# An embedding-gather and interaction tower: the first stage reordered, weight slices evicted in pairs, one-hot operands made early

### Which function is being tuned?

```python
e = stack([tbl_f[ids[:, f]] for f in range(26)], axis=1)     # 512 x 26 x 32, float32
x1 = einsum('bik,bjk,hij->bhk', e, e, W1) + b1               # 128 outputs
x2 = einsum('bik,bjk,hij->bhk', x1, e, W2) + b2              # 128 outputs
z = sum(concat([x1, x2], axis=1), axis=-1)                   # 512 x 256
h = concat([z, dense_ctx], axis=1)                           # 512 x 272
h = relu(h @ W_top1 + b_top1)                                # 512
h = relu(h @ W_top2 + b_top2)                                # 256
y = h @ W_top3                                               # 512 x 1
```

### Which lines change?

- Both block-diagonal operands have their own memory, and VectorE clears them, one ahead of everything, the other after the one-hot operands; before, ScalarE cleared the first and VectorE the second, late.
- The one-hot operands of all four tiles are made at the start; the look-ups of tiles 1 to 3 stand in and behind the F slices, and none stands between the `turns` of tile 0.
- F slices are written to two banks and evicted two at a time; the products of tile 0 come earlier on VectorE, and the sums into `wsym` later, beside the `turns` of tile 0.
- ScalarE alone evicts `WT`.
- `dense_part` of the next tile stands ahead of `y_sums`.
- `Wt2` is loaded behind the last look-up; some tiles share memory.

The number, the order and the places of the gathers on GpSimd are as before, and so is the order of `rows_to_columns` and `products` of tiles 1 to 3.

```diff
-        e_diag = [sb("e_diag", [P, STEPS, QUADS, COLS])[:, :, :, :],
-                  region1[:, STEPS * PAIRS:STEPS * PAIRS + DIAG].rearrange(
-                      "p (s q j) -> p s q j", j=COLS, q=QUADS)]
+        e_diag = [sb(f"e_diag{n}", [P, STEPS, QUADS, COLS])[:, :, :, :] for n in (0, 1)]
...
+        hot = region3[:, SLOTS * P:SLOTS * P + TILES * 2 * NL * P].rearrange("p (t g n) -> p t g n", t=TILES, g=2)
+        chosen = sb("chosen", [P, NL, WAYS, EMB])
...
+        p_t1, p_zh = ps_two("p_t1"), ps_two("p_zh")
+        p_t = [[ps("p_t00"), ps("p_t01")], [p_t1[:, 0, :], p_t1[:, 1, :]]]
+        p_z2, p_h1, p_x, p_w = p_zh[:, 0, :], p_zh[:, 1, :], ps("p_x"), ps("p_w")
         p_w2 = [p_t[0][0], p_t[0][1], p_w, p_x]
-        p_f = [p_t[1][0], p_t[1][1], p_z2, p_h1]
+        p_f = [p_t1, p_zh]
         p_wt = [p_w, p_x]
-        p_over, p_rows = [p_t[0][0], p_w, p_x, p_w], [p_t[0][1], p_z2, p_h1, p_z2]
+        p_over, p_rows = p_t[1] + [p_z2, p_h1], [p_x, p_w, p_z2, p_h1]
...
+        SLICES = [(25, 26), (23, 25), (21, 23), (19, 21), (17, 19), (15, 17), (14, 15), (13, 14), (11, 13),
+                  (9, 11), (8, 9), (6, 8), (4, 6), (2, 4), (0, 2)]
...
+            sp.wait_ge(look_done, TILES)
+            sp.dma_start(wt2[:, :, :], Wt2.rearrange("(c p) n -> p c n", p=P)).then_inc(top_in, 16)
...
-            act.wait_ge(constants, 2)
-            nc.scalar.copy(e_diag[0][:, :, :, :].rearrange("p s q j -> p (s q j)"),
-                           zero_one[:, 0:1].to_broadcast([P, DIAG])).then_inc(diag0_zero, 1)
-            nc.scalar.copy(pairs[0][:, :, 0], zero_one[:, 1:2].to_broadcast([P, STEPS]))
-            act.wait_ge(diag0_zero, 1)
-            for q in range(QUADS):
-                part = slice(q * EMB, (q + 1) * EMB)
-                last = nc.scalar.copy(e_diag[0][part, :, q, 0:COLS:COLS - 1],
-                                      zero_one[part, 1:2].unsqueeze(2).to_broadcast([EMB, STEPS, 2]))
-            last.then_inc(static_ready[0], 1)
...
+            def save_f(n):
+
+                j0, j1 = SLICES[n]
+
+                banks = p_f[n % 2][:, 0:j1 - j0, :]
+                act.wait_ge(f_done, n + 1)
+                own = BB0 if j0 < A else ROWS0 if j0 < TOP else HIGH
+                for j in reversed(range(j0, j1)):
+                    bank = p_f[n % 2][:, j1 - 1 - j, :]
+                    if j >= A:
+
+                        nc.scalar.copy(wsym[:, slot(0):slot(A), bb_row(j)], bank[:, XU + (j - A) * A:XU + (j - A + 1) * A])
+                back = slice(slot(j1) - 1, slot(j0) - 1, -1)
+                nc.scalar.copy(wsym[:, back, 0:own], banks[:, :, 0:own])
+                if j0 >= CUT:
+                    (_, _, s, half), = mid_cols(j0, j1)
+                    nc.scalar.copy(wsym[:, s + j1 - j0 - 1:s - 1:-1, half:half + MID], banks[:, :, MM:XU])
+                c0, c1 = (KEPT if j0 < A else XU), (FW if j0 >= TOP else FW0)
+                nc.scalar.copy(F[:, j0:j1, c0 - KEPT:c1 - KEPT][:, ::-1, :], banks[:, :, c0:c1]).then_inc(f_saved, 1)
...
+            save_f(0)
+            save_dense()
+            for n in range(1, len(SLICES)):
+                save_f(n)
+                if n == 3:
+                    act.wait_ge(s_ready_dve, 1)
+                    nc.scalar.copy(wsym[:, Z1_ONE, 1:ROWS0], S[:, 1:ROWS0]).then_inc(wsym_z1, 1)
+                if n == 4:
                     spread(0, 0)
-                if j == 6:
+                if n == 6:
                     spread(0, 1)
-                if j == 2:
+                if n == 10:
                     spread(0, 2)
             spread(0, 3)
             spread(0, 4)
...
-            for i in range(0, WT_BANKS, 2):
+            for i in range(WT_BANKS):
                 n = min(4, WSLOTS - 4 * i)
                 act.wait_ge(wt_done, i + 1)
                 nc.scalar.copy(WT[0:ROWS0, 4 * i:4 * i + n, :],
-                               p_wt[0][0:ROWS0, 0:n * P].rearrange("p (s h) -> p s h", h=P)).then_inc(wt_saved[0], 1)
+                               p_wt[i % 2][0:ROWS0, 0:n * P].rearrange("p (s h) -> p s h", h=P)).then_inc(wt_saved, 1)
...
+            def diag_static(n):
+
+                nc.vector.memset(e_diag[n][:, :, :, :], 0.0).then_inc(diag_zero[n], 1)
+                dve.wait_ge(diag_zero[n], 1)
+                for q in range(QUADS):
+                    last = nc.vector.memset(e_diag[n][q * EMB:(q + 1) * EMB, :, q, 0:COLS:COLS - 1], 1.0)
+                last.then_inc(static_ready[n], 1)
+
+            def pairs_static(n):
+                nc.vector.memset(pairs[n][:, :, 0:1], 1.0).then_inc(static_ready[n], 1)
+
+            diag_static(0)
+            pairs_static(0)
...
+            split_rows()
+            first_sums()
+            for t in range(TILES):
+                one_hot(t)
             first_weights()
-            split_rows()
+            diag_static(1)
             dve.wait_ge(which_ready, 1)
...
+            choose(0)
+            rows_to_columns(0, 0)
+            rows_to_columns(0, 1)
+            products(0, 0)
             for m in reversed(range(20, FIELDS - 1)):
                 high_pairs(m)
-            one_hot(0)
+            products(0, 1)
+            group(0, 2)
             for m in reversed(range(A, 20)):
                 high_pairs(m)
-            choose(0)
-            group(0, 0)
+            group(0, 3)
+            group(0, 4)
+            choose(1)
             top_fields()
-            group(0, 1)
             top_pairs()
             middle_first()
             dve.wait_ge(high_two, NB - 1)
             own_high_rows(CUT, A)
             middle_second()
-            group(0, 2)
             low_pairs_first(4, CUT)
-            group(0, 3)
             low_pairs_first(0, 4).then_inc(low_first, 1)
-            group(0, 4)
             dve.wait_ge(low_first, 1)
             low_pairs_second()
             own_high_rows(0, CUT)
             low_of_middle_pairs()
             middle_low("low").then_inc(wsym_ready, 1)
-            one_hot(1)
             dve.wait_ge(wsym_ready, 1)
-            statics(1)
-            choose(1)
-            one_hot(2)
+            pairs_static(1)
             choose(2)
-            one_hot(3)
             choose(3)
...
-            for i in range(1, WT_BANKS, 2):
-                n = min(4, WSLOTS - 4 * i)
-                dve.wait_ge(wt_done, i + 1)
-                nc.vector.tensor_copy(WT[0:ROWS0, 4 * i:4 * i + n, :],
-                                      p_wt[1][0:ROWS0, 0:n * P].rearrange("p (s h) -> p s h", h=P)
-                                      ).then_inc(wt_saved[1], 1)
...
+            pe.wait_ge(ident_b_ready, 1)
+            pe.wait_ge(over_ready, 1)
+            for t in range(TILES):
+                spread_over(t)
...
+            pe.wait_ge(table_in, 16 * NL)
+            look_up(0)
+            pe.wait_ge(hot_ready, 2 * TILES)
...
+            for n, (j0, j1) in enumerate(SLICES):
+                pe.wait_ge(w2t_saved, next(i for i, (c0, c1) in enumerate(W2T) if c0 <= j0) + 1)
+                if n >= 2:
+                    pe.wait_ge(f_saved, n - 1)
+                width = FW if j0 >= TOP else FW0
                 for j in reversed(range(j0, j1)):
-                    n = f_count(j + 1)
-                    if n >= 4:
-                        pe.wait_ge(f_saved, n - 3)
-                    width = FW if j >= TOP else FW0
-                    nc.tensor.matmul(p_f[n % 4][:, 0:width], w2T[:, j, :], S[:, 0:width], start=True, stop=True
-                                     ).then_inc(f_done, 1)
-
-                if i == 1:
-                    pe.wait_ge(w2t_saved, len(W2T))
-                    pe.wait_ge(ident_b_ready, 1)
-                    pe.wait_ge(over_ready, 1)
-                    spread_over(0)
-                if i == 2:
-                    pe.wait_ge(table_in, 16 * NL)
-                    look_up(0)
+                    last = nc.tensor.matmul(p_f[n % 2][:, j1 - 1 - j, 0:width], w2T[:, j, :], S[:, 0:width],
+                                            start=True, stop=True)
+                last.then_inc(f_done, 1)
+
+                if n == 3:
+                    look_up(1)
+            pe.wait_ge(f_saved, len(SLICES) - 1)
+            look_up(2)
+            look_up(3)
...
-            pe.wait_ge(f_saved, FIELDS)
+            pe.wait_ge(f_saved, len(SLICES))
             pe.wait_ge(dense_saved, 1)
-            pe.wait_ge(pairs_ready, NG)
-            pe.wait_ge(diag_ready, NG)
-
-            between = {0: (1, spread_over), 2: (1, look_up), 3: (2, spread_over), 4: (2, look_up),
-                       5: (3, spread_over), 7: (3, look_up)}
-            for k in range(TURNS):
-                turn(0, k)
-                if k in between:
-                    t, step = between[k]
-                    step(t)
-            pe.wait_ge(rows_ready, TILES)
-
+            turns(0)
+
+            pe.wait_ge(rows_ready, 2)
             pe.wait_ge(wsym_ready, 1)
-            pe.wait_ge(wsym_z1, 1)
```

(139 more changed lines are left out.)

### What does the profiler show before the change?

The page is one execution under the profiler, slowest core; times in us unless marked ns, Lnnn a source line. Parts: engine busy times, 40 slices in busy tenths (PEclk is TensorE's granted clock), DMA queues, the critical chain, the costliest instruction groups (busy, mean ns, idle before and its releaser), DMA issues.

```text
span 176.2 us, 3281 instructions
## 1 busy us (share of the span) xinstructions
PE 142.7 (81%) x1169; PEld 128.4 (73%) x1169; DVE 100.4 (57%) x377; ACT 94.7 (54%) x330; POOL 99.5 (57%) x96
## 2 busy tenths in 40 slices
PE   0083999773069959678998999998999998999994
PEld 0073567431069959656996999997999997999993
DVE  2800038999998847247970467990557980553010
ACT  0299696994646414435965333994344993441031
POOL 1877777778787777777797777797730000000000
PEclk9999799999558987999999999999999999999999
DMA  5833700100000000111000100200100100000000
GB/s 148 344 124 29 248 17 11 17 12 8 11 11 11 17 15 13 25 28 18 11 4 15 15 15 15 41 0 11 17 11 7 24 2 0 4 0 10 20 0 0
DMA packets 7350, 5.86 MB, mean 33 GB/s; under 512 B 3473, under 2 KB 6805, under 8 KB 7206
## 3 DMA queue, kind: packets, MB, share of 16 engines
q1 hardware_dynamic: 3566, 3.31, 6.5%
q0 software_dynamic: 2816, 1.45, 5.4%
q10 hardware_dynamic: 952, 0.89, 1.7%
HBM read 5.18 MB, written 0.00 MB: 29 GB/s over the span
## 4 chain that ended last, share of the span: by engine, by line
PE 63%; DVE 19%; ACT 10%; ACTq 4%; issue 3%; DVEq 0%
PE p_z L847 17%; PE p_t L826 14%; PE p_t L834 8%; DVE region L596 6%; DVE pairs L578 5%; PE p_x L887 3%; ACTq L298 2%; PE p_t L808 2%; PE p_z L887 2%; ACT e_diag L302 2%; DVE region L479 2%; PE p_h L780 2%; DVE rows L528 2%; PE p_x L847 2%; PE p_h L854 1%
## 5 line engine op out<-in xcount | busy, mean ns | idle before, releaser
L286 POOL DMA_INDIRECT rows<-in_tbl,idx x88 | 98.7, 1121 | 29.3 <-issue 26.5
L333 ACT COPY region<-p_t 124x352 f32<-124x352 f32 x32 | 14.5, 452 | 31.8 <-PE p_t L826 31.6
L847 PE MATMUL p_z<-region 124*128 124x128 f32 x256 | 29.6, 277 | 0.0
L847 PEld LDWEIGHTS p_z<-region 124*128 124x128 f32 x256 | 28.9, 192 | 0.5
L826 PE MATMUL p_t<-e_diag,pairs 128*124 128x108 f32 x128 | 19.3, 300 | 8.8 <-ACT e_diag L325 8.8
L738 DVE COPY L<-p_t 74x208 f32<-74x208 f32 x24 | 8.9, 371 | 28.4 <-PE p_t L834 28.3
L826 PEld LDWEIGHTS p_t<-e_diag,pairs 128*124 128x124 f32 x128 | 17.4, 212 | 9.5 <-issue 9.5
L578 DVE TENSOR_TENSOR pairs<-eT 128x288 f32<-128x288 f32 (+11 forms) x62 | 17.1, 348 | 0.2
L826 PE MATMUL p_t<-region 128*124 128x108 f32 x128 | 17.1, 277 | 0.0
L578 DVE TENSOR_TENSOR region<-eT 128x288 f32<-128x288 f32 (+11 forms) x62 | 16.8, 372 | 0.0
L325 ACT COPY e_diag<-eT 32x160 f32<-32x160 f32 (+2 forms) x40 | 14.3, 359 | 4.3 <-DVE eT L561 3.9
(11 more groups left out here) (129 smaller groups left out, 237.8 us busy)
## 6 DMA issues: line engine op xcount, KB each, us to landing
region<-in_L_rec_W SPq DMA_DIRECT2D x1, 1664.0 KB, 8.3
rows<-in_tbl,idx POOLq DMA_INDIRECT x88, 2.4
wt<-in_W_top SPq DMA_DIRECT2D x2, 512.0 KB
region<-in_tbl ACTq DMA_DIRECT2D x4, 125.0 KB
w<-in_L_rec_W ACTq DMA_DIRECT2D x1, 338.0 KB, 3.3
gmix<-L SPq DMA_DIRECT2D x4, 56.0 KB
gmix<-L SPq DMA_DIRECT2D x4, 30.0 KB
gmix<-L SPq DMA_DIRECT2D x4, 28.0 KB
```

The source lines that it names most:

```text
L286: pool.indirect_dma_start(rows[:, t, f * EMB:(f + 1) * EMB], None, tables[f], bass.IndirectOffsetOnAxis(ap=idx[:, t, f:f + 1], axis=0),).t ...
L333: nc.scalar.copy(T[0:ROWS0, t % 2, 0:LONG, cols].rearrange("p s (b q) -> p s b q", q=QUADS), sums[0:ROWS0, 0:LONG, :, :])
L847: last = nc.tensor.matmul(out, w, x, start=(n == 0), stop=(n == len(terms) - 1))
```

### How long did it take before?

| | |
|---|---|
| median of 3 runs | 178.1 us (177.29 to 178.89) |
| profiled execution: device time, span | 178.0 us, 176.2 us |
| busy share TensorE / VectorE / ScalarE / GpSimd | 81% / 57% / 54% / 57% |
| gathers: number, busy, median from issue to landing | 88, 98.7 us, 2.4 us |
| TensorE from 42 to 48 us | 0.00 us busy |
| granted clock of TensorE from 48 to 54 us | 0.50 |
| two groups of eight L826 in the chain: at 66.41 us, behind a stretch at 0.88, and at 68.83 us | 1.62 us and 0.90 us |

### What did the forecast say?

Bound: the last gather, then all tile 3's products, so turns start at 140.4 us. Tail of 27.8 us less 1.1 us gives span 167.1 us; about 1 us clock and 1.8 us outside the span make 170 us (166 to 174, 8 in 10).

### Did it help?

Run time went down by 3.7%.

The changed kernel takes 172.79 us (median of 10 runs), beside 178.25 us for the kernel before (median of 10 runs); the ratio is 0.9633, with a 95% interval of 0.9584 to 0.9683. Ratios here compare fast runs alone (of the changed kernel six of the ten, 170.66 to 173.04 us, mean 171.71 us), so they are not the quotients of the medians. The profiled execution took 173.19 us, with a span of 171.4 us.

A forecast was written before the change was run, and what follows sets the result against it.

The forecast's parts named there:

- two terms of the tail: After tile 3's turns start: 1.1 us less for the dense part moved ahead, about 1 us more for a lower clock.
- the last gather lands at about 131.5 us: GpSimd's untouched gathers: then 0.4 us transpose and 8.38 us products start tile 3's turns near 140.4 us, 8.0 us earlier.
- the early part gains over 20 us: Up to tile 0's first z: from about 82 to 60 us; TensorE alone could start tile 3's turns near 128 us.
- 1.1 us off the tail: Old tail of 27.8 us from tile 3's turns, less 1.1 us of dense part moved ahead of the turns.
- 1 us for the lower clock: TensorE idles some 5 us ahead of tile 3's turns; a lower granted clock behind that costs about 1 us.
- The way to the other side: Fuller VectorE lengthens three or four more gathers; last lands 15 us later, time 185 us; chance of slower 0.03.

### Why was the prediction right about the bound and off in two terms of the tail?

The main cause of the measured outcome: the change brought the first z (the sums that `z_sums` makes for tile 0) 17.4 us forward, but the gathers kept their pace, and only 4.8 us of span were gained (176.2 to 171.4 us in the profiled executions), because the last gather with all of tile 3's products behind it became the bound: tile 3's `turns`, the matmuls that make its third-order sums, could start only behind them, at 140.83 us. With the gathers of tiles 1 to 3 left out, and tile 0's rows used for these tiles, the changed kernel's span fell from 171.4 to 159.8 us. The same edit in the kernel before gave 175.2 us, beside 176.2 us. With each group's products taken right behind its own transpose, and the gathers all there, the changed kernel took 0.939 of the kernel before instead of 0.963.

Point by point:

- *The prediction said that the last gather lands at about 131.5 us and tile 3's turns start at about 140.4 us, 8.0 us earlier than before.* Right: in the profiled run it landed at 132.2 us, the products ran from 132.42 us for 8.35 us, and the turns started at 140.83 us, 7.6 us earlier. The sum itself was loose: 128.71 us and 2.4 us from issue to landing make 131.1 us and not 131.5 us, and from 131.5 us on 0.4 us and 8.38 us make 140.3 us; together 139.9 us, so that by luck the looseness brought the forecast nearer to 140.83 us. The last gather started at 129.88 us, 1.2 us later than before, as all gathers together were busy 99.8 us instead of 98.7 us.
- *It said that the early part gains over 20 us: first z at about 60 us, and TensorE alone ready for tile 3's turns near 128 us.* Too much: the first z started at 65.53 us, and without the gathers tile 3's turns started at 132.03 us. As both lie below 140.83 us, this miss cost the forecast nothing.
- *It took 1.1 us off the tail, the time from tile 3's turns to the end, for the dense part (the matmuls of `dense_part`) that moves ahead of y.* This step failed. The dense part had filled a wait: z can't start before ScalarE has evicted the last turn. From the start of the last group of turns to z it was 1.71 us before the change, 1.71 us after it, with TensorE idle for 1.02 us, and 1.71 us in the changed kernel with the dense part put back. The term measured nothing instead of 1.1 us.
- *It added 1 us for the lower clock behind TensorE's idle stretch.* Mis-sized for the profiled run: TensorE idled 2.87 us ahead of tile 3's turns, not some 5 us, the granted clock went from 1.00 (2.4 GHz) to 0.50 (1.2 GHz) and stayed there until about 146 us, and the turns took 14.3 us instead of 11.6 us, 2.7 us more. With 2.7 us of extra matmuls in that gap the clock stayed at 1.00 and the turns took 11.6 us. The timed ratios with and without these matmuls, 0.961 and 0.963, don't separate, so the average cost is open. The Trainium skill (TensorE: Matmul & The Clock Gate, section "Part 1: The HAM clock gate") tells of just these two rates, set by how busy TensorE has been; the trace agrees with 0.50 and 1.00.
- *The sum.* In the profiled runs the start of tile 3's turns moved by -7.57 us, the stretch from there to z by +2.71 us (15.35 us instead of 12.64 us), and the rest by less than 0.1 us: -4.8 us together. The prediction had -8.0, -0.1 (its 1 us less its 1.1 us) and 0, so a span 3.3 us too short; its 170 us were 2.8 us below the measured 172.79 us, inside its range of 166 to 174 us.
- *The way to the other side was that a fuller VectorE lengthens the gathers.* It exists, but did not grow: the long gathers of tiles 2 and 3 were 4.16 and 5.87 us before and 5.25 and 5.27 us after. The trace of the kernel with the dense part put back has one of 8.02 us, and there the turns of tile 3 start 3.15 us later. So this term now sits on the path, where it had slack before.

### What carries over to other kernels?

A gain early in a kernel is worth what the slowest independent stream leaves of it: follow each stream that the change does not touch (here the gathers) to its last landing, add the work that stands behind that landing, and compare with where the change would put the consumer. Work that waits for the whole of a stream, like these products behind five transposes, should be taken piece by piece once the stream is the bound, and what the later pieces then hold up should be looked at as well: with the products taken group by group, tile 3's turns came only 2.6 us earlier, as TensorE then waited 1.88 us for ScalarE to save tile 2's z. An instruction taken off the path in program order may only have filled a wait; look at what else the next instruction waits for before its time is taken off the sum.

### What was not expected of the hardware?

A long gather on GpSimd beside a run of VectorE products stayed busy until just behind their end. In the changed kernel the gathers of 5.25 and 5.27 us ended at 77.71 and 109.61 us, 0.82 us behind products that ended at 76.89 and 108.79 us; before, the one of 5.87 us ended 0.82 us behind as well (119.67 and 118.85 us), and the one of 4.16 us 0.81 us behind (92.23 and 91.42 us). With the products cut into groups of at most 2.83 us, one transpose between two of them, the longest gather after 60 us was 1.81 us, and it too ended 0.81 us behind its group (64.80 and 63.99 us). This end is no rule for every run of VectorE: beside the weight sums (79 small sums from 40.74 to 52.38 us in the changed kernel) the longest gather took 3.20 us and ended at 52.00 us, 0.38 us ahead of theirs. The first three gathers beside the products of tile 1 took 0.99, 1.00 and 1.01 us in the changed kernel's trace; why only the fourth was held is open. The Trainium skill (SBUF — State Buffer, section "Who interferes with whom") states that a two-input VectorE operation contends with GpSimd's reads, and tells of a probe in which `tensor_tensor` did not stall a DMA as `tensor_copy` did. Here the held gathers stand beside `tensor_tensor` alone, which agrees with the first; against the probe the measurement decides. No run here looks at the ports themselves.
